# Scan sums of the last two groups by accumulating transposes on TensorE

### Which function is being tuned?

```python
delta = softplus(x @ W_delta.T + delta_bias)
B_sel = (x @ W_B.T).reshape(B, L, D, 16)
C_sel = (x @ W_C.T).reshape(B, L, D, 16)
dA = delta[..., None] * A
A_bar = exp(dA)
Bx = (A_bar - 1) / dA * delta[..., None] * B_sel * x[..., None]
# over time t:
h = A_bar[t] * h + Bx[t]
y[t] = sum(h * C_sel[t], axis=-1)      # over the 16 states
```

### What was edited?

For groups 2 and 3 GpSimd's add is left out. TensorE transposes each product tile (four 128 x 128 transposes) and accumulates the transposes in PSUM bank 2, two tiles behind the scan. After the 16th tile VectorE adds the first sum to h in mid-scan, and the bank is then used for the packed tiles. After the last tile VectorE adds both halves of the packed sum to h; the transposes of the finished sums and the fold's matmuls are left out. A scan output's buffer is now free when its transposes are done. The last two tiles' transposes (the lag `Y_LAG` is 2) follow in the tail's first step.

```diff
--- before.py
+++ after.py
@@ -243,7 +243,7 @@
         s_as, s_ws, s_wxs, s_a0 = signal("s_as", NT), signal("s_ws", NT), signal("s_wxs", NT), signal("s_a0", NT)
         s_bps, s_cps = signal("s_bps", NT), signal("s_cps", NT)
         s_bx, s_hs, s_pr, s_sum = signal("s_bx", NT), signal("s_hs", NT), signal("s_pr", NT), signal("s_sum", NT)
-        s_yT, s_res = signal("s_yT", 2), signal("s_res", 2)
+        s_yT, s_res, s_rest = signal("s_yT", 2), signal("s_res", 2), signal("s_rest", 1)
         kn_stats, kn_aggr, kn_norm = signal("kn_stats", 2 * GB), signal("kn_aggr", 2 * GB), signal("kn_norm", 2 * GB)
         kn_eps, kn_rstd = signal("kn_eps", 2), signal("kn_rstd", 2)
         kT, kTa, kTr = signal("kT", 1), signal("kTa", 1), signal("kTr", 1)
@@ -268,6 +268,12 @@
         T_SPAN, M_SPAN, S_SPAN = (0, 0.97), (0, 1), (0, 0.99)
         S_TIMES = 2 * NT * [1.3] + [3, 4, 2, 3, 4, 4, 3, 2, 3]
         SETUP = (range(1, 7), range(7, NCH))
+
+        Y_BANK, Y_LAG = 2, 2
+
+        def sums_on_pe(g):
+
+            return g >= G - 2
 
         def scan_bank(g, i, c):
 
@@ -521,6 +527,8 @@
 
             def add_product(g, k):
 
+                if sums_on_pe(g):
+                    return
                 half = k // N1
                 wait(e, s_pr, g, k + 1)
                 if k:
@@ -1157,6 +1165,21 @@
                     again(e, s_pr, g, NT)
                 scan_product(bank(scan_bank(g, i, 1)), NT + i, g % 2).then_inc(s_cps.sem, 1)
 
+            def sum_product(g, k):
+
+                wait(e, s_pr, g, k + 1)
+                if k == 0 and g == G - 2:
+                    wait(e, t_ptl, G - 1, 3 * GB)
+                elif k == 0:
+                    again(e, s_res, g, 2)
+                elif k == N1:
+                    wait(e, s_res, g, 1)
+                for b in range(GB):
+                    last = mm(bank(Y_BANK, P, T * b, T * b + T), s_h[:, k % NH, T * b:T * b + T], ident[:, :],
+                              start=k % N1 == 0 and b == 0, stop=k in (N1 - 1, NT - 1) and b == GB - 1, is_transpose=True,
+                              skip_group_check=True)
+                last.then_inc(s_sum.sem, 1)
+
             def scan_step(g, slot):
                 i, second = divmod(slot, 2)
                 tail = slot - 2 * NT
@@ -1165,8 +1188,13 @@
                         scan_b(g, 0)
                     scan_c(g, i)
                 elif i < NT:
+                    if sums_on_pe(g) and i >= Y_LAG:
+                        sum_product(g, i - Y_LAG)
                     if i + 1 < NT:
                         scan_b(g, i + 1)
+                elif tail == 0 and sums_on_pe(g):
+                    for k in range(NT - Y_LAG, NT):
+                        sum_product(g, k)
                 elif tail == 0:
                     wait(e, s_sum, g, NT)
                     wait(e, s_pr, g, NT)
@@ -1520,24 +1548,37 @@
                 hg = h[:, g % 3, :, :]
                 i, second = divmod(slot, 2)
                 tail = slot - 2 * NT
+                y = bank(Y_BANK).rearrange("p (b c) -> p b c", b=GB)
                 if i < NT and not second:
+                    if sums_on_pe(g) and i == N1 + Y_LAG:
+                        wait(e, s_sum, g, N1)
+                        tt(hg[:, :, 0:P], hg[:, :, 0:P], y, ALU.add).then_inc(s_res.sem, 1)
                     tile_bx(g, i)
                     tile_scan(g, i)
                 elif i < NT:
                     tile_product(g, i)
+                elif tail == 0 and sums_on_pe(g):
+                    wait(e, s_sum, g, NT)
+                    wait(e, s_res, g, 1)
+                    tt(hg[:, :, P:C], hg[:, :, P:C], y[:, :, 0:CR], ALU.add).then_inc(s_rest.sem, 1)
+                    wait(e, s_rest, g - (G - 2), 1)
+                    tt(hg[:, :, P:C], hg[:, :, P:C], y[:, :, CR:P], ALU.add).then_inc(s_res.sem, 1)
                 elif tail == 0:
                     for j in range(2):
                         wait(e, s_yT, g, j + 1)
                         tt(hg[:, 2 * j:2 * j + 2, :], hg[:, 2 * j:2 * j + 2, :],
                            bank(6 + j, P, 0, 2 * C).rearrange("p (b c) -> p b c", b=2), ALU.add).then_inc(s_res.sem, 1)
                 elif tail == 1:
-                    ln_moments(g, 0, hg, kn_st, kn_mv, kn_stats, kn_aggr, lambda b: wait(e, s_res, g, b // 2 + 1))
+                    ln_moments(g, 0, hg, kn_st, kn_mv, kn_stats, kn_aggr,
+                               lambda b: wait(e, s_res, g, 2 if sums_on_pe(g) else b // 2 + 1))
                 elif tail == 2:
                     ln_apply(g, 0, k_xn, hg, kn_mv, kn_rs, kn_aggr, kn_rstd, kn_norm)
                 elif tail == 3:
                     wait(e, kT, g, 1)
                     e.tensor_copy(k_xr[:, :], bank(7, CR)).then_inc(kTr.sem, 1)
                 elif tail == 5:
+                    if sums_on_pe(g):
+                        again(e, o_out, g, 16)
                     for j in range(2):
                         wait(e, f_dn, g, j + 1)
                         tt(k_y[:, 2 * j:2 * j + 2, :], bank((7, 6)[j], P, 0, 2 * C).rearrange("p (b c) -> p b c", b=2),
```

### What did one profiled run look like?

One profiled execution on the slowest core, in us unless ns is written; L12 is line 12 of the kernel. 1 busy time (PEld: TensorE's weight loads), 2 busy tenths in 40 slices (PEclk: granted clock), 3 DMA queues, 4 the chain that ended last, 5 costly groups with the idle time before them and its releaser, 6 DMA issues.

```text
span 931.4 us, 12672 instructions
## 1 busy us (share of the span) xinstructions
PE 692.9 (74%) x4458; PEld 463.2 (50%) x4458; DVE 640.7 (69%) x1068; ACT 387.3 (42%) x644; POOL 430.9 (46%) x480
## 2 busy tenths in 40 slices
PE   3764578958769997789589997797599858657743
PEld 2553455947625674458345763484257427322222
DVE  3456644465458678985677779957785894479983
ACT  2263436235555643444546443533563332253410
POOL 4021223021236773741376656612557563279961
PEclk9876779878879999999889997999899878889985
DMA  5133211000000000000000000000000000000000
GB/s 155 46 123 116 83 62 68 12 1 1 12 12 12 1 12 2 1 2 1 28 25 1 1 2 0 1 2 1 18 1 1 1 0 2 1 17 1 0 1 17
DMA packets 8877, 19.59 MB, mean 21 GB/s; under 512 B 1992, under 2 KB 4712, under 8 KB 8048
## 3 DMA queue, kind: packets, MB, share of 16 engines
q1 hardware_dynamic: 8816, 18.78, 6.0%
HBM read 17.20 MB, written 1.57 MB: 20 GB/s over the span
## 4 chain that ended last, share of the span: by engine, by line
PE 43%; DVE 34%; issue 9%; ACT 9%; POOL 4%; DMA 1%; DVEq 0%; POOLq 0%; SPq 0%; ACTq 0%
DVE scan_arena L1510 9%; DVE scan_arena L1501 5%; PE ps L818 4%; PE ps L822 4%; PE ps L821 4%; PE ps L820 4%; PE ps L819 4%; PE ps L1103 4%; PE ps L1055 3%; PE ps L1031 2%; PE ps L1044 2%; PE ps L1019 2%; DVE scan_arena L1517 2%; POOL ln_rs L457 2%; DVE ln_st L1264 2%
## 5 line engine op out<-in xcount | busy, mean ns | idle before, releaser
L540 POOL TENSOR_TENSOR scan_arena<-scan_arena,s_x 128x512 f32<-128x512 f32 x96 | 153.3, 1597 | 102.1 <-ACT scan_arena L753 102.1
L1510 DVE TENSOR_TENSOR_SCAN scan_arena<-scan_arena 128x512 f32<-128x512 f32 x96 | 168.4, 1754 | 3.3
L818 PE MATMUL ps<-x_h,sw_h 128*128 128x512 f16 x200 | 84.0, 420 | 105.6 <-DVE scan_arena L1517 53.5
L533 POOL TENSOR_TENSOR scan_arena<-scan_arena 128x512 f32<-128x512 f32 x88 | 128.2, 1457 | 23.4 <-DVE scan_arena L1517 23.3
L744 ACT ACTIVATE scan_arena<-s_dt,a_all 128x512 f32<-128x512 f32 x96 | 68.4, 716 | 74.8 <-DVE scan_arena L1510 74.7
L818 PEld LDWEIGHTS ps<-x_h,sw_h 128*128 128x128 f16 x200 | 20.8, 104 | 152.3 <-DVE scan_arena L1517 75.9
L819 PE MATMUL ps<-x_l,sw_h 128*128 128x512 f16 x200 | 82.8, 414 | 0.0
L1501 DVE SCALAR_TENSOR_TENSOR scan_arena<-ps,ra_all,scan_arena 128x512 f32<-128x512 f32 x96 | 71.0, 740 | 16.8 <-POOL scan_arena L540 14.2
L820 PE MATMUL ps<-x_h,sw_l 128*128 128x512 f16 x200 | 82.4, 412 | 0.0
L821 PE MATMUL ps<-x_d,sw_d 128*128 128x512 f16 x200 | 82.4, 412 | 0.0
L822 PE MATMUL ps<-x_e,sw_d 128*128 128x512 f16 x200 | 82.3, 411 | 0.0
(11 more groups left out here) (266 smaller groups left out, 1811.9 us busy)
## 6 DMA issues: line engine op xcount, KB each, us to landing
scan_arena<-in_w_scan_dram SPq DMA_DIRECT2D x5, 1280.0 KB
x_raw<-in_x_t_dram SPq DMA_DIRECT2D x16, 256.0 KB, 3.1
scan_arena<-in_w_exp_dram SPq DMA_DIRECT2D x3, 768.0 KB
w<-in_w_dram SPq DMA_DIRECT2D x1, 1728.0 KB
out_dram<-scan_arena SPq DMA_DIRECT2D x4, 384.0 KB, 2.6
scan_arena<-in_w_att_dram SPq DMA_DIRECT2D x1, 1152.0 KB
scan_arena<-in_w_att_dram SPq DMA_DIRECT2D x1, 576.0 KB
tproj<-in_tproj_dram SPq DMA_DIRECT2D x1, 144.0 KB, 2.5
```

The source lines that it names most:

```text
L533: tt(s_acc[:, half, :], s_acc[:, half, :], s_h[:, k % NH, :], ALU.add).then_inc(s_sum.sem, 1)
L540: tt(s_w[:, i % NW, :], s_w[:, i % NW, :], s_x[:, i // N1, :], ALU.mult).then_inc(s_wxs.sem, 1)
L818: mm(o, a[0], b[0], start=True, stop=False)
L1510: e.tensor_tensor_scan(s_h[:, i % NH, :], s_a[:, i % NA_, :], s_w[:, i % NW, :], 0.0, ALU.mult, ALU.add).then_inc(s_hs.sem, 1)
```

### How fast was the old version?

| before | value |
|---|---|
| time, median of 3 | 930.46 us (929.79 to 933.54) |
| the profiled execution | 933.17 us, span 931.4 us |
| PE busy | 692.9 us (74%) |
| DVE busy | 640.7 us (69%) |
| POOL busy | 430.9 us (46%) |
| ACT busy | 387.3 us (42%) |
| mean granted PE clock | 0.881 |
| chain that ended last | PE 43%, DVE 34%, issue 9%, ACT 9%, POOL 4% |

### What did the forecast say?

It took VectorE and GpSimd as full in the last stage, with TensorE the limit after the change. 930.46 - 9.5 (period) - 2 (tail) + 0.7 (mid-scan addition) gave about 919 us, range 908 to 928.

### Did it help?

The kernel now needs 1.5% less time.

The kernel took 917.31 us (915.15 to 920.06) against 931.89 us before: ratio 0.985, 95% interval 0.982 to 0.987, so 14.6 us faster. (Both are medians of four runs; the 930.46 us known earlier was the median of three.) The prediction said 919 us with a range of 908 to 928.

A forecast was written before the change was run, and what follows sets the result against it.

The forecast's parts named there:

- The cause: Last stage: GpSimd's add slows VectorE's scan beside it, 2.01 us against 1.33 beside a short copy; the change removes it.
- TensorE as the new limit: Last stage: four transposes 0.66 plus ten matmuls 2.31 make the period 2.97 us, saving 0.45 on some 21 tiles, 9.5 us.
- The addition in mid-scan: Last stage: adding the first sum to h in mid-scan costs VectorE some 0.7 us.
- strongest way to a slower kernel: GpSimd's multiplication starts just ahead of each scan and slows it; period stays 3.42 us, total 933 us; slower given 0.06.
- Stage 4 at zero: Stage before the last: transposes on full TensorE lose 4 us over six tiles, lighter scans give about as much back.
- The tail: Kernel's end: the last add of 1.27 us and the fold's matmuls go, saving an estimated 2 us.

### Why the prediction came out near, and which step failed

**The cause was right.** The prediction said that GpSimd's add of each tile slows VectorE's scan beside it. The kernel is 14.6 us faster mainly because that add no longer holds up the scan; a shorter tail adds a little. In the last stage, where one group's scan runs alone, the scan fell from 2.01 to 1.23 us and the period of a tile from 3.42 to 2.64. With an add that nobody waits for put back on GpSimd, the scan took 1.77 us and the period 3.19, and the kernel took 931.5 us, no different from before: the last stage gave back 10.9 of its 16.0 us, and the stage before it, which then had both the adds and the transposes, took 3.4 more. With a memset of nearly the same length in the add's place the scan took 1.22 us and the kernel 916.29, with GpSimd busy throughout the 25 us looked at.

So of the two operations put back, the one that reads its buffer costs the scan time, and the one that only writes does not. The Trainium skill says the same, in "SBUF — State Buffer", under "Who interferes with whom": a VectorE instruction with two inputs in SBUF contends with a GpSimd instruction that reads SBUF, "not with one that only writes it". Here the traces agree, with scans of 1.77 us beside the add and 1.22 beside the memset.

Which of the two pays shows in which starts first. In a tile of the changed kernel where GpSimd's multiplication (1.27 us long where it starts first) started 0.08 us after the scan (850.48 against 850.40), the scan took 1.23 us and the multiplication 2.23, its 1.27 and 0.96 more. In another tile it started 0.29 us ahead:

```profile
880.75 1.27 POOL L548 TENSOR_TENSOR scan_arena<-scan_arena,s_x 128x512 f32<-128x512 f32 x1 [0.39 <-ACT scan_arena L761]
...
881.04 2.06 DVE L1538 TENSOR_TENSOR_SCAN scan_arena<-scan_arena 128x512 f32<-128x512 f32 x1
```

There the multiplication took 1.27 us and the scan 2.06. So in these tiles the two do not share: the first takes the time that it takes alone, and the second gives way.

**The step that failed: TensorE as the new limit.** The prediction charged 0.66 us for a tile's four transposes and 2.31 us for its ten matmuls, and took the sum, 2.97 us, as the new period. Both were too high: each counts up to the end of the last instruction, while the next one starts before that end. The row of 0.66 us and the one behind it, in the kernel before:

```profile
802.20 0.66 PE L922 MATMUL ps<-ident,xn 128*128 128x128 f32 x4 [1.89 <-DVE xn L1278]
...
802.70 0.60 PE L924 MATMUL ps<-ident,xn 128*128 128x128 f32 x4
```

The second four start 0.50 us after the first. Between matmuls in the changed kernel, at a granted clock of 1.00, four transposes (851.37) hold up the next matmul (851.80) by 0.43 us. The ten matmuls start 0.215 us apart, 2.15 us for ten; the 2.31, a mean of busy time, holds the last of each ten by its whole length, as 9 x 0.215 + 0.38 is 2.32. TensorE's tile is 2.59 us (the transposes start at 851.37 and 853.96), just below VectorE's 2.64. With one transpose of four left in each tile the period stayed 2.64, so VectorE sets it. So 21 tiles save 0.775 us each (3.42 less 2.645) instead of 0.45: 16.3 us, not 9.5.

**The addition in mid-scan cost more than its own time.** The prediction gave it 0.7 us. The scans around it start at 871.54, 874.78, 878.03, 881.04 and 884.52: 12.98 us for four periods, 2.4 more than four of 2.645. Its lines, and those of the first scan that it hits:

```profile
873.41 0.68 DVE L1555 TENSOR_TENSOR h<-h,ps 128x512 f32<-128x512 f32 x1
...
874.23 0.63 PE L1178 MATMUL ps<-ident,scan_arena 128*128 128x128 f32 x4 [1.94 <-DVE h L1555]
874.26 1.27 POOL L548 TENSOR_TENSOR scan_arena<-scan_arena,s_x 128x512 f32<-128x512 f32 x1 [0.39 <-ACT scan_arena L761]
...
874.78 1.83 DVE L1538 TENSOR_TENSOR_SCAN scan_arena<-scan_arena 128x512 f32<-128x512 f32 x1
```

VectorE's instruction itself delays the next by 0.6 us. TensorE waits for it before it may reuse the PSUM bank of the sums, and its clock falls (stretches of the kernel after: length, busy PE, PEld, DVE, ACT, POOL, granted clock):

```profile
869.50:872.30 2.80, 2.79 (x15) 1.30 (x13) 2.73 (x4) 1.35 (x2) 2.41 (x3) 1.00 0.00 0
872.30:874.20 1.90, 0.00 (x0) 0.00 (x1) 1.86 (x4) 1.35 (x2) 1.57 (x2) 1.00 0.00 0
874.20:878.30 4.10, 4.07 (x13) 1.76 (x14) 4.00 (x5) 1.35 (x2) 1.51 (x3) 0.58 0.00 0
878.30:882.00 3.70, 3.70 (x22) 2.20 (x21) 3.35 (x4) 1.35 (x2) 3.31 (x4) 1.00 0.02 4
```

After 1.9 us without work the clock is mostly at its lower level (1.2 GHz; 0.58 in the mean), and the matmuls start 0.43 us apart. VectorE then waits 0.28 us for TensorE, and in two tiles GpSimd's multiplication starts ahead of the scan, which takes 1.83 and 2.06 us, 0.6 and 0.8 more than 1.22. Together that is 2.3 of the 2.4 us. With the sums moved for the last group alone, the last stage runs the same code, but only one scan was hit (1.83), and the same four periods lost 1.2 us: so the addition cost 1.2 to 2.4 us from one profile to another. The prediction named that collision as its strongest way to a slower kernel, in every tile; from the second scan of the last stage on it came in these two alone, because otherwise the scan starts 0.08 us earlier.

**Stage 4 at zero came out, with a balance that the runs show in part.** In the stage before the last the prediction set 4 us lost by the transposes against as much gained by lighter scans. The stage took 163.60 us before and 163.62 after. Its 24 scans took 40.6 us in all before and 33.5 after, so they did become lighter. With one transpose of four it took 159.9, so the other three cost some 4 us. With add and transposes together it took 167.0. But TensorE's granted clock in the stage moved too: 0.89 before, 0.92 after, 0.89 with the adds put back, 0.90 with one transpose of four. What the clock gave is not separated from what the scans gave. All of these carry the 2 us by which the same stage differed between two profiles. With the sums moved for the last group alone, the kernel took 918.01 us, no different from the whole change.

**The tail** gave back 2.7 us (4.36 to 1.63) where 2 were estimated.

**The sum.** The last stage, by the two traces: 79.9 to 66.2 us from its first multiplication to its last product (13.7; 16.3 less the 2.4 in mid-scan is 13.9), and 2.7 in the tail, 0.5 lost behind it: 16.0. The medians differ by 14.6; the profiled execution of the changed kernel lost 2.9 us in stages that the change does not touch, so single profiles are no closer than that. The forecast's terms, 9.5 and 2 less 0.7, add to a gain of 10.8 us (919.7 us rather than 919), some 4 us too small. The total came near partly by luck: the period was taken too long, which left 6.8 us out, and the addition in mid-scan was priced 1.7 us too cheap, with the opposite sign. Also, the kernel before measured 931.89 us, where the forecast started from 930.46.

### What carries over to other kernels?

Where VectorE and GpSimd both look full, ask whether one holds up the other before counting either as a limit: compare the same instruction in a tile where the other engine does something else, here a scan of 1.33 us in the tile with a short copy against 2.01 beside an add. Beside a VectorE instruction with two inputs in SBUF, an add on GpSimd cost time although nobody waited for its result, and a memset did not. Price an operation on TensorE by how far apart its neighbours start in a like place, and not by the length of a row: four transposes had rows of 0.60 to 0.66 us, and in full flow the next matmul started after 0.43.

### What did the runs show of the hardware that was not expected?

A memset on GpSimd that ran beside the scan cost the scan nothing (1.22 us), and GpSimd could be busy for 25.00 of 25 us without setting the period. An offset of less than 0.1 us between two engines' starts went with which one paid about 1 us: with GpSimd's multiplication 0.08 us behind the scan they took 2.23 and 1.23 us, and in the run with the memset, in the one tile where it started 0.06 us ahead (870.53 against 870.59), 1.27 and 2.28. Transposes accumulated in a PSUM bank started 0.11 us apart in a row (0.43 for four), with TensorE's granted clock at 1.00.
